# One compact list of expert rows in SBUF in place of per-expert lists in DRAM, routing by four blocks, no zero fill

## The diff under test

The zero fill is taken out. The router's choice and the ranks are worked out for four blocks (one tile) at once, and the rows are scattered into a `g_scr` of 4096 rows, ordered by tile and within it by expert. After routing, the index `gidx` puts them in order of expert: 32 groups of 128 rows are gathered by indirect DMA, transposed and kept in SBUF in `xy`, 16 of them before the first expert and 16 during its W3 units. For each expert VectorE copies four runs of 512 columns, whose starts are read from SBUF into registers, to `xtm`. ScalarE writes the W3 results back into `xy` at the same places, in two copies for each unit. `xy` is transposed once, in 16 groups among the last expert's W3 units and 16 after them. At the end eight blocks are gathered and eight residual blocks loaded ahead, where it was two. The weight ring goes from 14 to 8 pieces, `attnb` from 11 to 9 tiles, `qsl` from 6 to 5. The diff, cut:

```diff
-NQS = 6
-NAT = 11
-NWR = 14
+NQS = 5
+NAT = 9
+NWR = 8
+PITCH = 4612
+LEAD = 516
...
-    put(("ZF",), "SP", 1000, (("SL", 1), 0))
...
-        fill("LG", (b,), 450, ("TP", b), "DVE", 2500, (("TE", b), 120))
-        put(("GE", b), "ACT", 250, (("TP", b), 150))
-        fill("RK", (b,), 150, ("PO", b), "DVE", 4500, (("TP", b), 120), more=[(("GE", b), 150)])
-        put(("SC", b), "POOL", 2500, (("PO", b), 150))
+        fill("LG", (b,), 450, ("TC", b), "DVE", 150, (("TE", b), 120))
+        if tb == 3:
+            put(("TG", i), "DVE", 1800, *[(("TC", 4 * i + n), 100) for n in range(4)])
+            put(("GE", i), "ACT", 250, (("TG", i), 150))
+            fill("RK", (i,), 250, ("PO", i), "DVE", 1800, (("TG", i), 120), more=[(("GE", i), 150)])
+            for n in range(4):
+                put(("SC", 4 * i + n), "POOL", 2100, (("PO", i), 150))
...
-    g_scr = nc.dram_tensor("g_scr", [NEXP * OWN, DM], BF16).ap()
-    y_scr = nc.dram_tensor("y_scr", [NEXP * OWN, DM], BF16).ap()
+    g_scr = nc.dram_tensor("g_scr", [2 * OWN, DM], BF16).ap()
+    y_scr = nc.dram_tensor("y_scr", [2 * OWN, DM], BF16).ap()
...
-    ytm = sb("ytm", [128, 3, 2, TT], BF16, at=hat + 65536)
-    ytok = sb("ytok", [128, 16, DM], BF16, at=hat + 65536 + 6144)
...
+    xy = sb("xy", [128, NCH * PITCH + TT], BF16, at=hat + 65536)
+    xrow = sb("xrow", [128, 3, DM], BF16, at=hat + 65536 + 2 * (NCH * PITCH + TT))
...
+    xyv = xy[:, 0:NCH * PITCH].rearrange("p (k c) -> p k c", k=NCH)
+    ystage = sb("ystage", [128, 16, DM], BF16, at=base)
+    acc_a = sb("acc_a", [128, 8, DM], F32, at=at)
+    acc_b = sb("acc_b", [128, 8, DM], F32, at=hat)
+    yg = sb("yg", [128, 8, 2, DM], BF16, at=hat + 32768)
...
-                elif kind == "ZF":
-                    sp.wait_ge(S["g_ms"], 5)
-                    for n in range(16):
-                        sp.dma_start(out=g_scr[1024 * n:1024 * (n + 1), :].rearrange("(p a) c -> p a c", p=128),
-                                     in_=zero[:, :, :].rearrange("p a b -> p (a b)").unsqueeze(1).broadcast_to([128, 8, DM])).then_inc(S["st_z"], 16)
...
-                    sp.wait_ge(S["d_yt"], 16 * e)
-                    sp.dma_start(out=y_scr[OWN * (e - 1):OWN * e, :].rearrange("(a p) c -> p a c", p=128),
-                                 in_=ytok[:, :, :]).then_inc(S["st_y"], 16)
...
+            sp.wait_ge(S["p_uv"], 32 * NEXP)
+            for n in range(8):
+                sp.dma_start(out=acc_a[:, n, :], in_=x2_scr[128 * n:128 * (n + 1), :]).then_inc(LA[n], 16)
+            for t in range(16):
+                sp.wait_ge(S["d_yt"], t + 1)
+                sp.dma_start(out=y_scr[128 * t:128 * (t + 1), :], in_=xrow[:, t % 3, :]).then_inc(S[f"st_y{t % 3}"], 16)
+            for t in range(16, 32):
+                if t % 2:
+                    sp.wait_ge(S["a_yt"], (t - 15) // 2)
+                else:
+                    sp.wait_ge(S["d_yt"], 16 + (t - 14) // 2)
+                sp.dma_start(out=y_scr[128 * t:128 * (t + 1), :], in_=ystage[:, t - 16, :]).then_inc(S["st_y"], 16)
+            sp.wait_ge(S["p_y"], 16 * NEXP)
+            for n in range(8):
+                sp.dma_start(out=acc_b[:, n, :], in_=x2_scr[128 * (n + 8):128 * (n + 9), :]).then_inc(LA[n + 8], 16)
             for n in range(NBLK):
-                if n >= 2:
-                    sp.wait_ge(S[f"st_o{n % 2}"], 16 * (n // 2))
-                else:
-                    sp.wait_ge(S["p_y"], 16 * NEXP)
-                sp.dma_start(out=acc[:, n % 2, :], in_=x2_scr[128 * n:128 * (n + 1), :]).then_inc(S[f"ld_a{n % 2}"], 16)
-                if n:
-                    sp.wait_ge(S["d_sum"], 2 * n)
-                    sp.dma_start(out=y_out[128 * (n - 1):128 * n, :], in_=acc[:, (n - 1) % 2, :]).then_inc(S[f"st_o{(n - 1) % 2}"], 16)
-            sp.wait_ge(S["d_sum"], 2 * NBLK)
-            sp.dma_start(out=y_out[128 * (NBLK - 1):, :], in_=acc[:, 1, :]).then_inc(S["st_o1"], 16)
-            for n in range(2):
-                sp.wait_ge(S[f"st_o{n}"], 16 * 8)
+                sp.wait_ge(S["d_sum"], 2 * (n + 1))
+                acc = acc_a if n < 8 else acc_b
+                sp.dma_start(out=y_out[128 * n:128 * (n + 1), :], in_=acc[:, n % 8, :]).then_inc(S["st_o"], 16)
+            sp.wait_ge(S["st_o"], 16 * NBLK)
...
+                def row_load(t):
+                    if t >= 3:
+                        g.wait_ge(S["p_xt"], t - 2)
+                    g.indirect_dma_start(xrow[:, t % 3, :], None, g_scr[:, :], bass.IndirectOffsetOnAxis(gidx[:, t:t + 1], 0),
+                                         bounds_check=bound, oob_is_err=False).then_inc(S[f"ld_g{t % 3}"], 16)
...
+                g.wait_ge(S["d_m"], 1)
+                for t in range(19):
+                    row_load(t)
+                for n in range(NWR, NWR + 16):
+                    piece_load(n)
...
+                    if n >= 8:
+                        g.wait_ge(S["d_sum"], 2 * (n - 7))
                     for r in range(2):
-                        g.indirect_dma_start(yg[:, n % 2, r, :], None, y_scr[:, :], bass.IndirectOffsetOnAxis(ypos[:, n, r:r + 1], 0),
-                                             bounds_check=bound, oob_is_err=False).then_inc(S[f"g_y{n % 2}"], 16)
+                        g.indirect_dma_start(yg[:, n % 8, r, :], None, y_scr[:, :], bass.IndirectOffsetOnAxis(ypos[:, n, r:r + 1], 0),
+                                             bounds_check=bound, oob_is_err=False).then_inc(S[f"g_y{n % 8}"], 16)
...
+            def rows_out(t):
+
+                if t == 0:
+                    pe.wait_ge(S["a_ye"], 32 * (NEXP - 1))
+                elif t == 16:
+                    pe.wait_ge(S["a_ye"], 32 * NEXP)
+                if 4 <= t < 20:
+                    pe.wait_ge(S["d_yt"], t - 3)
+                elif t >= 20:
+                    pe.wait_ge(S["a_yt" if t % 2 else "d_yt"], (t - 19) // 2 if t % 2 else 16 + (t - 18) // 2)
+                for kc in range(NCH):
+                    m = pe.transpose(ps[2 + t % 4 // 2][:, t % 2, :].bitcast(BF16)[:, 128 * kc:128 * (kc + 1)],
+                                     xyv[:, kc, 128 * t:128 * (t + 1)], ident_b)
                 m.then_inc(S["p_yt"], 1)
...
-                pe.wait_ge(S["d_xe"], 16 * (e + 1))
+                pe.wait_ge(S["d_xc"], 4 * (e + 1))
...
-                        if e + 1 < NEXP:
-                            rows_in(16 * (e + 1) + 2 * c + h)
-                        if 2 * c + h:
-                            rows_out(y - 1)
-            rows_out(16 * NEXP - 1)
+                        for t in [y % 16 - 1] if 0 < y % 16 < 15 else [14, 15] if y % 16 == 15 else []:
+                            if e == 0:
+                                rows_in(16 + t)
+                            if e == NEXP - 1:
+                                rows_out(t)
+            for t in range(16, 32):
+                rows_out(t)
...
+                start = [a.value_load(starts[0:1, e, j:j + 1], min_val=0, max_val=2 * OWN) for j in range(4)]
                 for y in range(16 * e, 16 * (e + 1)):
+                    c, h = divmod(y - 16 * e, 2)
                     a.wait_ge(S["p_y"], y + 1)
-                    if y >= 3:
-                        a.wait_ge(S["p_yt"], y - 2)
-                    a.copy(ytm[:, y % 3, :, :], ps[y % 2][:, :, :]).then_inc(S["a_ye"], 1)
+                    for n in range(2):
+                        ge(a, S["a_ye"], 2 * y + n)
+                        a.copy(xy[:, bass.ds(start[2 * h + n] + PITCH * c, TT)], ps[y % 2][:, n, :]).then_inc(S["a_ye"], 1)
...
+            def own_rows(e):
+
+                for j in range(4):
+                    start = v.value_load(starts[0:1, e, j:j + 1], min_val=0, max_val=2 * OWN)
+                    first = xy[:, bass.ds(start + LEAD, TT)]
+                    v.tensor_copy(xtm[:, :, j, :], bass.AP(first.tensor, first.offset, [list(first.ap[0]), [PITCH, NCH], [1, TT]])).then_inc(S["d_xc"], 1)
...
+            for n in range(4):
+                v.wait_ge(S[f"st_g{n}"], 32 * 4)
+            for n in range(2):
+                v.wait_ge(S[f"st_x{n}"], 16 * 8)
+            v.memset(xyv[:, :, 0:LEAD], 0.0)
+            v.memset(xy[:, NCH * PITCH:], 0.0).then_inc(S["d_xe"], 1)
+            for t in range(16):
+                rows_in(t)
             v.wait_ge(S["d_m"], 2)
-            v.tensor_scalar(yt1[:, :, :], posl[:, :, :], 2, 511, ALU.logical_shift_right, ALU.bitwise_and).then_inc(S["d_x"], 1)
-            v.wait_ge(S["d_x"], done + 5)
-            v.tensor_tensor(ypos[:, :, :], ypos[:, :, :], yt1[:, :, :], ALU.bitwise_or).then_inc(S["d_m"], 1)
-
-            def rows_in(n):
-                t = n % 16
-                v.wait_ge(S["p_xt"], n + 1)
-                v.tensor_copy(xtm[:, :, :, 32 * t:32 * (t + 1)],
-                              ps[2][:, n % 2, :].bitcast(BF16).rearrange("p (c j i) -> p c j i", c=NCH, j=4)).then_inc(S["d_xe"], 1)
-
-            def rows_out(y):
-                c, h = divmod(y % 16, 2)
```

(146 more changed lines are left out.)

266 lines of the change are left out of this document (134 added, 132 removed), and 4 rows, old and new, of the table SEMS.

## What the kernel has to compute

```python
x = x + attn(layernorm(x))     # x (2, 8192, 1024); 16 heads of 64, rope, page-causal mask, 8 latent keys
h = layernorm(x)
top_vals, top_idx = top_k(h @ Wg, 2)              # 8 experts, 2 for each token
weights = softmax(top_vals) placed at top_idx
for e in range(8):
    u, v = h @ W1[e], h @ W2[e]                   # 1024 -> 2048
    out += ((u * sigmoid(u) * v) @ W3[e]) * weights[..., e]
x = x + out
```

## The kernel as it stood

| | before |
|---|---|
| runs of the kernel | 3033.29, 3036.14, 3304.98 us; median 3036.14 us |
| span of the profiled execution | 3040.7 us (the slowest core, core 0) |
| spans of all cores | 2994.9 to 3040.7 us |
| busy on core 0 | PE 2385.8 us (78%), DVE 1283.2 us (42%), ACT 1552.6 us (51%), POOL 318.5 us (10%) |
| moved by DMA | 445.33 MB, mean 146 GB/s |
| chain that ended last | PE 62%, DMA 12%, issue 7%, ACT 6%, DVE 5% |

### Its profile

How to read it: one execution, slowest core, us unless ns; L and a number is a source line. 1 busy time by engine, 2 the same in 40 slices (tenths; PEclk the granted TensorE clock), 3 DMA queues, 4 the chain that set the end, 5 groups by cost and what they waited for, 6 DMA issues and landing times.

```text
span 3040.7 us, 61628 instructions; the slowest of 8 cores (2994.9 to 3040.7 us)
## 1 busy us (share of the span) xinstructions
PE 2385.8 (78%) x25898; PEld 1388.3 (46%) x26057; DVE 1283.2 (42%) x2392; ACT 1552.6 (51%) x1882; POOL 318.5 (10%) x482
## 2 busy tenths in 40 slices
PE   0373485889799798899999788769989999999930
PEld 0131132333333332323323222249989889989830
DVE  0762264454443723424433001255645545645524
ACT  0020343538578286688888899714434434434410
POOL 1011011020110201001001000011101101101012
PEclk9797697999899999999999999969999999999965
DMA  9479666335633435423435622148999999999657
GB/s 177 123 213 314 184 184 138 116 95 178 142 87 96 121 91 110 110 87 88 143 98 109 137 74 77 49 135 161 189 191 183 189 191 174 189 192 197 138 146 241
DMA packets 189776, 445.33 MB, mean 146 GB/s; under 512 B 33856, under 2 KB 42432, under 8 KB 186944
## 3 DMA queue, kind: packets, MB, share of 16 engines
q0 software_dynamic: 63760, 180.91, 30.4%
q1 hardware_dynamic: 125744, 260.47, 29.7%
HBM read 437.15 MB, written 130.02 MB: 187 GB/s over the span
## 4 chain that ended last, share of the span: by engine, by line
PE 62%; DMA 12%; issue 7%; ACT 6%; DVE 5%; SPq 4%; another core or an unknown queue 4%; POOL 0%; ACTq 0%; DVEq 0%
PE ps L968 8%; PE ps L976 8%; PE ps L849 7%; PE ps L990 7%; PE ps L822 7%; PE ps L868 7%; PE ps L796 5%; ACT prob L1041 5%; PE ps L878 4%; SPq L572 3%; DMA ctb<-stab 3%; DMA xrow<-g_scr 2%; PE ps L929 2%; PE ps L897 2%
## 5 line engine op out<-in xcount | busy, mean ns | idle before, releaser
L1041 ACT ACTIVATE prob<-ps 128x1024 bf16<-128x1024 f32 (+3 forms) x1280 | 1062.3, 900 | 291.3 <-PE ps L849 284.2
L849 PE MATMUL ps<-qsl,kseg 64*128 64x512 bf16 (+3 forms) x2560 | 386.1, 353 | 89.6 <-ACT prob L1041 47.5
L1070 ACT ACTIVATE hid<-ps 128x1024 bf16<-128x1024 f32 x256 | 261.9, 1023 | 278.6 <-PE ps L976 278.6
L1304 DVE TENSOR_TENSOR hid<-hid,ps 128x1024 bf16<-128x1024 bf16 x256 | 312.7, 1221 | 198.7 <-ACT hid L1070 198.7
L868 PE MATMUL ps<-prob,vseg 128*64 128x512 bf16 (+3 forms) x2560 | 359.8, 361 | 40.8 <-DVE prob L1162 35.9
L1162 DVE TENSOR_TENSOR prob<-prob,mask_sb 128x256 bf16<-128x256 bf16 x512 | 140.3, 288 | 396.2 <-ACT prob L1041 393.1
L968 PE MATMUL ps<-xtm,ring 128*128 128x0 bf16 x4096 | 276.4, 222 | 20.8 <-DVE ytok L1294 17.7
L976 PE MATMUL ps<-xtm,ring 128*128 128x0 bf16 x4096 | 277.6, 222 | 7.9 <-issue 7.9
L796 PE MATMUL ps<-xb,wk_sb 128*128 128x512 bf16 x966 | 252.8, 395 | 29.9 <-DVE rot_sb L1146 17.8
L990 PE MATMUL ps<-hid,ring 128*128 128x0 bf16 x4096 | 259.6, 224 | 19.2 <-DVE hid L1304 19.0
L822 PE MATMUL ps<-wv_sb,xb 128*128 128x512 bf16 x958 | 248.2, 385 | 11.9 <-issue 3.9
(11 more groups left out here) (133 smaller groups left out, 1901.7 us busy)
## 6 DMA issues: line engine op xcount, KB each, us to landing
ring<-wuvy POOLq DMA_DIRECT2D x192, 512.0 KB, 12.3
kseg<-k_scr SPq DMA_DIRECT2D x160, 256.0 KB, 3.0
vseg<-v_scr SPq DMA_DIRECT2D x160, 256.0 KB, 3.6
xs<-xr SPq DMA_DIRECT2D x64, 512.0 KB, 4.6
g_scr<-xn2t SPq DMA_DIRECT2D x16, 2048.0 KB, 23.2
xrow<-g_scr SPq DMA_DIRECT2D x128, 256.0 KB, 5.9
y_scr<-ytok SPq DMA_DIRECT2D x8, 4096.0 KB, 38.5
xb<-xt POOLq DMA_DIRECT2D x16, 1024.0 KB, 22.7
```

Source lines behind the costliest of these rows:

```text
L849: m = pe.matmul(pS[h][:, hd, cols(u)], kseg[64 * hd:64 * (hd + 1), s % NKV, k0:k0 + 128], qsl[64 * hd:64 * (hd + 1), P % NQS, cols(u)])
L1041: a.activation(out, pS[h][:, :, cols(u)], AF.Exp, scale=SCALE).then_inc(S["a_exp"], 1)
L1070: a.activation(hid[:, c, h, :, :], ps[2 * (v % 2)][:, :, :], AF.Silu).then_inc(S["a_si"], 1)
L1304: v.tensor_tensor(part, part, ps[2 * (u % 2) + 1][:, :, :], ALU.mult).then_inc(S["d_h"], 1)
```

## Measured

Run time went down by 8.6%.

| | before | after |
|---|---|---|
| median of the runs | 3034.72 us | 2770.84 us |
| span of the profiled execution | 3040.7 us | 2767.2 us (the slowest core, core 3) |
| spans of all cores | 2994.9 to 3040.7 us | 2719.4 to 2767.2 us |
| busy PE, DVE, ACT, POOL | 2385.8, 1283.2, 1552.6, 318.5 us | 2300.0, 1169.6, 1579.3, 356.7 us |
| moved by DMA | 445.33 MB | 361.25 MB |

The ratio is 0.9139, with a 95% interval of 0.9119 to 0.9159: 264 us less, where 134 us were forecast. One of the four executions of each kernel ran at a lower clock on one die and took longer: the ratio and all comparisons of stages leave such executions out, and without them the two times are 3033.29 and 2769.06 us, again 264 us apart.

The account below looks back on a forecast made before the run. The prediction took TensorE to bound the experts' loop and ScalarE the stage with the shorter rings. Its terms, 3036 - 60 - 86 - 40 + 12 + 30 + 10 = 2902 us, were taken as 2900 us, range 2845 to 2960 us.

Parts of the forecast that it names:

- the tail's gain: Tail of 125 us: the 17 us store goes, eight blocks in flight overlap loads with sums; 85 us expected, 40 less.
- The zero fill: Early, TensorE stands still 82.5 us until queries arrive; 60 us booked, as other loads still fill part of the gap.
- The loop: Experts' loop, bound by TensorE: 192 fewer groups of transposes, 86 us less; expert 1's exposed copies, 12 us back.
- The price of a group: Experts' loop: a group of eight transposes costs 0.45 us, from units 2.18 us apart with 1.73 us of matmuls.
- the border between an expert's parts: Experts' loop: no term given; the loop was read as TensorE-bound, 703 of 760 us busy.
- Transfers in the loop: Experts' loop: no term given for transfers; TensorE was taken as the bound.
- Expert 1's exposed copies: Experts' loop: VectorE's copies are exposed only for expert 1, since 16 groups of rows come first; 12 us back.
- The passage: Attention to experts: four blocks' scatters at the end, small VectorE operations, GpSimd gathers and four copies; 30 us more.
- Shorter rings: Stage that ScalarE bounds: shorter rings for attention outputs and queries cost perhaps 10 us.
- ScalarE's two register-addressed copies: W3 units: two copies should stay under 1.74 us per unit, as one of double width takes 1.02 us.
- the slower side: W3 units: register reads and addressing hold ScalarE over 2.9 us each, 128 times 1.2 us; about 3070 us; slower 0.02.

## Looking back

### Why the prediction was wrong

The time forecast was 2900 us, with a range from 2845 to 2960 us, and 2770.84 us were measured. The direction was right, and so was the size of the tail's gain. Three sizes were off and one term had the wrong sign. By the medians of the stages the loop lost 57 us more than forecast, the stage up to the end of attention lost 57 us more as well, and the passage from attention to the experts grew by 20 us less.

**The main cause.** The 264 us come from three places. Without the zero fill attention ends about 95 us earlier: with the fill alone put back into the changed kernel, it ended 95 us later, and the kernel took 2856.92 us, 86 us more. The experts' loop is shorter by 131 us; of this, 192 groups of transposes put back alone cost 72 us, and two stops of TensorE in each expert, put back one at a time, 18 and 21 us. The tail is shorter by 37.5 us. What else the change did up to the end of attention, 12 us less, and in the passage, 10.5 us more, nearly cancels.

**The zero fill, forecast at 60 us, measured at 95 us.** This step failed by its reasoning that other loads would still fill part of the gap. TensorE's wait for the first queries was 82.5 us before and 2.3 us after, and the wait for the first values shrank too (12.3 to 8.7 us). Nothing else filled the gap: between 210 and 255 us the changed kernel has a DMA share of 0.50, and TensorE is busy for 39.9 of the 45 us. The better way to the number was bytes over rate: 16 transfers of 2 MB are 33.6 MB, and a window within the fill moved 330 GB/s at a DMA share of 1.02 (full). That makes 102 us, in which TensorE got little done (9 of 72 us busy in that window). The Trainium skill, "HBM Reference", section "Specifications (TRN2)", gives about 358 GB/s as a core's share when both cores of a pair are running. The 330 GB/s measured on a chip with all cores at it lie just below that.

**The loop, forecast at 86 us less for 192 groups of transposes and 12 us back, measured at 131 us less.** The price of a group was sound: 0.45 us was read from the distance of two units, and the runs gave 0.44 us. Two things were missed. The smaller one is the count: 192 is the difference over the whole kernel, but within the loop, up to its last W3 matmul, it is 208 (238 groups before, 30 after), since 18 of the new ones come behind that matmul. The larger one is the border between an expert's parts, which the prediction put at nothing. The kernel before waited there for the last of the 32 hidden products (2.4 us each; the new one starts W3 with 31) and, one unit into the next expert, for the copy of the last results (2.5 us each). The waits of the loop show this directly, the same in the kernel before on all cores:

```profile
PE ps L990 <- DVE hid L1304: 19.0, 8, 2.4
PE ps L968 <- DVE ytok L1294: 17.7, 7, 2.5
```

and after the change on core 3:

```profile
PE ps L994 <- DVE xtm L1368: 12.8, 2, 6.5
PE ps L994 <- ACT xy L1108: 10.2, 6, 1.8
PE ps L1017 <- DVE hid L1386: 5.3, 8, 0.8
```

The prediction read the loop as "703 of 760 us busy", and took the change for a removal of busy time only; it also removed idle time. With each stop put back alone the loop grew by 18 and 21 us, a little more than pause and transposes, because behind some of the pauses TensorE's clock was granted at 0.50 at first. The Trainium skill says in "TensorE: Matmul & The Clock Gate", section "What's actually happening", that the throttled state is the default and that activity releases it. The trace agrees in direction: 0.50 in a stretch right behind a 2.4 us pause, though not behind every such pause.

Counted in the two traces themselves, medians of eight cores, TensorE's waits in the loop fall from 50 to 27 us, which is 23 us. The 208 groups are 92 us at 0.44 us. The time at a clock of 0.50 falls from 36 us, in 9 to 13 stretches, to 15 us, in two or three; TensorE had work for 35 and 10 us of it. Since it does 30 to 37 matmuls at 0.50 in the time of some 58 at full clock, that is about 10 us, an estimate. Together these are 125 of the 131 us.

**Transfers in the loop, forecast at nothing.** The kernel before, with only the wait ahead of W3 eased to 31 of 32 products, took 0.9982 (0.9955 to 1.0008) of its time. On average over the cores, TensorE's wait for VectorE's products in its loop fell by 13.9 us, and its wait for the rows rose by 12.2 us. So the old loop had a second limit close behind TensorE, 174 GB/s against 147 GB/s now, and that stop could only be given back together with the traffic. For the transposes this wasn't tried. With transposes, stops and transfers all put back into the changed kernel, the loop grew by 151 us, 40 us more than the sum of the runs without the transfers; but there TensorE waited for rows for 21.6 us, where it was 7.9 us in the kernel before, so the 40 us are likely too much for that kernel. How much of the 131 us belongs to the transfers alone can't be cut out exactly: the three parts of TensorE add up to 111 us without the 16 further groups, the old second stop was 4 us longer than the one put back, and the change also brought longer pauses between experts (20.8 us in all, expert 1's wait for its copies included, where it was 10.2 us).

**Expert 1's exposed copies, forecast at 12 us.** TensorE waited 12.8 us in two waits for the copies into `xtm`, of which expert 1's is 6.3 us; the other stands in front of expert 0. Expert 1's whole pause is some 9 us, where the later experts have 1.7 us, and behind it the clock is at 0.50 for 3 to 6 us of matmuls, some 2 us more by the same estimate. That makes 9 to 10 us, so the term was near.

**The passage, forecast at 30 us more, measured at 10.5 us more.** The gathers by GpSimd and the copies cost what one can see between last output projection and first expert: by the medians of eight cores the first row group comes 28.7 us after the last output projection, where it was 23.8 us, the 16 groups take 25.0 us where they took 20.8 us, and the first expert starts 6.8 us behind them, where it was 1.1 us. But the stretch of the last output projections is shorter, 28.5 us instead of 33.4 us; that this comes from the work for four blocks at once is likely, and not shown by a run. The term was three times too large.

**Shorter rings, forecast at 10 us more.** With the fill put back, attention still ended at 1926.1 us, 12 us earlier than in the kernel before (1938.3 us). So the rest of the change gained a little there. Which part did, the batches of four blocks or the new order of the queues, wasn't tried, and neither were the rings by themselves.

**The tail, forecast at 40 us less, measured at 37.5 us less.** This held in size; its parts were not put back one by one. The guess that ScalarE's two register-addressed copies would fit held as well: a pair took 1.29 us in a W3 unit of 1.8 us, so the way to the slower side never opened.

### What to carry to other kernels

A stage that is "92% busy" has two things to give, its busy time and its pauses; list the waits of the stage one by one and ask of each whether the change lets it live. Price a bulk transfer that stands in a queue ahead of something needed by its bytes over the rate in its own window, and assume that nothing hides it until a row shows what does. Count removed work for each stage by itself, as a total over the kernel hides what moves from one stage to the next. And before easing one wait, look at the DMA share of the stage: in the loop before, at 0.87, the time that a stop gave back went to the next late row, while the change that removed traffic along with the stops got both.

### What the runs showed of the hardware

A pause of 2.4 us on TensorE was followed by matmuls at a clock of 0.50 in one place (37 of them in 3.4 us) and at full clock in the next (58); on that core it was 0.50 behind five of eight such pauses. In the loop of core 0 before, which has two such pauses for each expert, the mean clock was 0.98; after the change, on core 3, it was 0.99. Sixteen plain transfers of 2 MB held the DMA engines of a core full (share 1.02, 330 GB/s), the SyncE queue took 99 us to hand them out, and TensorE waited 82.5 us for a 128 KB load of queries behind them. A group of eight 128x128 transposes among matmuls cost TensorE 0.44 us, while its busy time by itself reads 0.61 us. A ScalarE copy of 128x512 whose destination is addressed by a register took 588 ns, 58% of the 1012 ns of the old 128x1024 copy with a fixed address.
